# A graph kernel on one core: TensorE picks the rows of 64 of the second stage's edge columns by one-hot matrices

## The chip, the core and the metric

One core of one Trainium2 chip. The time is that of one execution on the device, in microseconds. A kernel is a program for five engines that run side by side and wait for each other on semaphores: TensorE (PE, matmuls and transposes into PSUM), VectorE (DVE), ScalarE (ACT), GpSimd (POOL) and SyncE (SP, which here only starts transfers). SBUF and PSUM are the memories on chip.

## The reference

Two graph layers on x of 6250 nodes x 256 features, over 200,000 edges sorted by `dst`:

```python
h = relu(layernorm(x))
x = x + segment_max(relu((h[dst] - h[src]) @ theta.T + tb + h[src] @ phi.T + pb), dst)   # layer 0
h = relu(layernorm(x))
aggr = segment_sum(edge_weight[:, None] * h[dst], src) + (1 + eps) * h   # edge_row = src, edge_col = dst
h = relu(relu(aggr @ W1 + b1) @ W2 + b2)
x = x + normalize(h) * scale + offset
```

All in fp32. The second layer takes for each edge one row of a table and adds it, weighted, to another node. The kernel multiplies by W1 first, so its table holds `h @ W1` (`table_hw` in DRAM, 49 blocks of 128 nodes).

## The kernel before

The edges lie as 128 partitions x 1563 columns (`CP`), each partition a run of consecutive edges. A **column** k is one edge of every partition. Both layers work in the same way: GpSimd gathers the 128 table rows that a column names, by one indirect transfer per column into a slot of `gring` (16 slots, that is 4 batches of 4 columns); VectorE folds the column into a running state, `sring[k] = sring[k-1] * keep + row` (line 1232, the second layer), where `keep` is 0 at the first edge of a node; SP stores each batch of states to DRAM. At the end the state at each node's last edge is its sum, and a last stage gathers these 49 blocks and finishes the layer.

The order of the program: a first phase normalizes and multiplies all node blocks and stores `table_b` (to about 85 us in the profiled execution); the first stage runs over the 1563 columns and beside it sorts the edges by `src` with a sorting network on VectorE, ScalarE and TensorE (to about 2020 us); a node phase makes `table_hw`, and leaves the same table on chip in `a_sb` (49 blocks of 128 x 256); the second stage runs over the 1563 sorted columns in 392 batches (`NBATCH`); a last phase (from about 4075 us) ends it.

In the second stage the engines do this for batch n, each in its own written order:

- GpSimd (lines 501 to 508): waits until batch n-4 is weighted, then starts four gathers from `table_hw` by the indices `idx1`.
- ScalarE (lines 667 to 677): waits for the gathers of batch n and for the folds of batch n-2, scales the four rows by the edge weights into two banks of PSUM (line 672, `weighted_row`: `swap` for odd batches, `partner` and `side_mm` for even ones), then in four of six batches counts one piece of a search (line 550).
- VectorE (lines 1227 to 1254): waits for `weighted`, folds four columns, and then does an odd piece: `pick_low_of` (line 971), `pick_of` (line 977), the own part `a_sb = a_sb * (1+eps) + b1` of one block (line 1245, `own_made`) or `x_sb + offset` (line 1248).
- TensorE: only the search, which finds for each block of nodes where its last edge lies: 49 x 4 pieces (`find_piece`, line 764), each one fp32 matmul of 512 or 28 columns into `found0` or `found1` in turn; ScalarE counts them.
- SP (lines 397 to 398): stores batch n when it is folded.

`keep0`, `src_i`, and the halves of PSUM named `side_tp` and `partner[:, 0:512]` aren't used in the second stage before the change.

Of the kernel before, what the change touches and what calls it, by code (L numbers as in the profile page):

```python
# [16 lines left out]
GROUP = 7  # L17
RING = 4
RECORDS_AT = 8
LIST_AT = 8  # L20
EDGES_AT = 24
LEAD = 8
# [57 lines left out]
def two_gnn_layers(nc, x, src, dst, edge_weight, theta_w, theta_b, phi_w, phi_b,  # L80
# [21 lines left out]
    TAIL = LEAD + PIECES * len(UNITS)  # L102
    assert D == 2 * P and NB % GROUP == 0 and 0 < NREST and N <= PAD and PAD < 1 << DST_BITS
    assert ENDS[0] % BATCH == 0 and CP <= SC and PFULL == P - 1 and 0 < PREST and TAIL + 2 * BATCH <= CP
    assert 3 * NB + 8 <= len(UNITS) and 6 * NB + 8 <= NBATCH

    RAW = {LEAD + PIECES * (3 * j + 4) + 2: j for j in range(NB)}
    TABLE_COLS = [k for k in range(CP) if k not in RAW]
# [21 lines left out]
    with ctx:  # L130
# [3 lines left out]
        def sem(name):  # L134
            return ctx.enter_context(nc.semaphore(name))
# [70 lines left out]
        weight = valbuf[1 - VALS_AT][:, 0:CP]  # L206
        keep1 = valbuf[VALS_AT][:, 0:CP]

        rows_in = gring[:, 0:2 * RING, :]
        rows_t = gring[:, 2 * RING:4 * RING, :]  # L210
        rows_u = sring[:, 0:2 * RING, :]
# [9 lines left out]
        swap_i = swap[:, :].bitcast(I32)  # L221
        tp = [found0[:, :], found1[:, :]]
        mm = [partner[:, 0:512], partner[:, 512:1024]]

        def weighted_row(n, s):
            banks = (swap[:, 0:512], swap[:, 512:1024]) if n % 2 else (partner[:, 512:1024], side_mm[:, :])
            return banks[s // 2][:, s % 2 * D:(s % 2 + 1) * D]
# [40 lines left out]
            ("comb", "stat", "root", "inverse", "ln", "norm", "turned", "copied", "product", "evac"))  # L268
        n_x, n_scaled, n_out = sem("n0_x"), sem("n1_scaled"), sem("n1_out")
        b2_loaded, b2_split = sem("b2_loaded"), sem("b2_split")  # L270
        weighted, own_made, offset_added = sem("weighted"), sem("own_made"), sem("offset_added")

        block = ctx.enter_context(nc.Block())
# [48 lines left out]

        def landed_upto(n):

            return 16 * sum(len(BATCHES[i]) for i in range(n % SLOTS, n + 1, SLOTS))

        def states_stored(n):

# [81 lines left out]
        def _(pool):  # L410
# [88 lines left out]
                pool.wait_ge(rows_stored[r], 2 * 16 * len(range(r, NP, RING)))  # L499
            pool.wait_ge(n_product[0], NP)  # L500
            for n in range(NBATCH):
                if n >= SLOTS:
                    pool.wait_ge(weighted, n - SLOTS + 1)
                pool.sem_inc(waited, 1)
                for k in BATCHES[n]:
                    pool.indirect_dma_start(  # L506
                        gring[:, k % SPAN, :], None, table_hw,
                        bass.IndirectOffsetOnAxis(ap=idx1[:, k:k + 1], axis=0)).then_inc(gathered[1][n % SLOTS], 16)
# [5 lines left out]
        def _(act):  # L514
# [29 lines left out]
            def count_piece(l, t, m):  # L544

                q = 4 * t + m
                act.wait_ge(row_found[l], q + 1)
                w = PIECE if m < 3 else LAST_PIECE
                piece = found[q % 2][:, 0:w]
                last = act.activation(piece, piece, ACT.Sign, bias=node_half[:, t:t + 1], scale=-1.0,  # L550
                                      accum_out=signs[:, t, m:m + 1])
                if m == 3:
                    last = act.activation(after_row[:, t:t + 1], found[q % 2][:, w:w + 1], ACT.Copy)
                last.then_inc(counted[l], 1)

            def sort_stage(unit):
# [108 lines left out]

            act.wait_ge(list_ready, 1)
            for n in range(NBATCH):
                act.wait_ge(gathered[1][n % SLOTS], landed_upto(n))
                if n >= 2:
                    act.wait_ge(folded[1], BATCHES[n - 2][-1] + 1)  # L670
                for s, k in enumerate(BATCHES[n]):
                    last = act.activation(weighted_row(n, s), gring[:, k % SPAN, :], ACT.Copy,  # L672
                                          scale=weight[:, k:k + 1])
                last.then_inc(weighted, 1)
                t, part = divmod(n, 6)
                if t < NB and 2 <= part < 6:
                    count_piece(1, t, part - 2)
# [26 lines left out]
        def _(pe):  # L704
# [51 lines left out]
            def find_piece(l, t, m):  # L756
                q = 4 * t + m
                if m == 0:
                    pe.wait_ge(picked[l], t + 1)
                if q >= 2:  # L760
                    pe.wait_ge(counted[l], q - 1)
                lo = 1 + m * PIECE
                w = PIECE if m < 3 else LAST_PIECE + 1
                pe.matmul(found[q % 2][:, 0:w], pick[:, t % 2, :], listf[:, lo:lo + w], start=True, stop=True)\  # L764
                    .then_inc(row_found[l], 1)

            def shift_counts(l):

                pe.wait_ge(cum_made[l], 1)
                pe.matmul(found[0][:, 0:NB], below[:, :], cum[:, 1:NB + 1], start=True, stop=False)  # L770
                pe.matmul(found[0][:, 0:NB], wrap[:, :], cum[:, 0:NB], start=False, stop=True).then_inc(cum_shifted[l], 1)
# [77 lines left out]
            pe.wait_ge(n_copied[0], NP)  # L849
            pe.wait_ge(gate_diag[1], 1)  # L850
            pe.matmul(side_tp[:, 0:P], ones[:, :], gate_rows[:, :], start=True, stop=True).then_inc(gate_spread[1], 1)
            for t in range(NB):
                for m in range(4):
                    find_piece(1, t, m)
            shift_counts(1)

            spread_carry(1)
# [21 lines left out]
        def _(dve):  # L879
            chained = [0]  # L880

            def chain(instruction):
                chained[0] += 1
                instruction.then_inc(dve_chain, 1)
                dve.wait_ge(dve_chain, chained[0])
# [339 lines left out]
            for n in range(NBATCH):  # L1225
                if n >= SLOTS:
                    dve.wait_ge(stored[1][n % SLOTS], states_stored(n - SLOTS))
                dve.wait_ge(weighted, n + 1)
                for s, k in enumerate(BATCHES[n]):
                    if k:  # L1230
                        dve.wait_ge(folded[1], k)
                    dve.scalar_tensor_tensor(sring[:, k % SPAN, :], sring[:, (k - 1) % SPAN, :],  # L1232
                                             keep1[:, k:k + 1], weighted_row(n, s), ALU.mult, ALU.add)\
                        .then_inc(folded[1], 1)
                if n == 1:
                    dve.wait_ge(gate_spread[1], 1)
                    dve.tensor_copy(gate_rows[:, :], side_tp[:, 0:P]).then_inc(gate_made[1], 1)
                t, part = divmod(n, 6)
                if t < NB and part == 0:
                    pick_low_of(1, t)  # L1240
                if t < NB and part == 1:
                    pick_of(1, t)
                if t < NB and part == 3:
                    dve.wait_ge(rows_stored[t // 2 % RING], stored_upto(1, t // 2))
                    dve.scalar_tensor_tensor(a_sb[:, t, :], a_sb[:, t, :], eps1[:, 0:1], b1_rows[:, :], ALU.mult, ALU.add)\
                        .then_inc(own_made, 1)
                if t < NB and part == 5:
                    dve.tensor_tensor(x_sb[:, t, :], x_sb[:, t, :], off_rows[:, :], ALU.add).then_inc(offset_added, 1)
                if n == 6 * NB + 2:
                    count_up(1)  # L1250
                if n == 6 * NB + 5:
                    last_edges(1, P * CP)
                if n == 6 * NB + 7:
                    split_b2()

            dve.wait_ge(gate_made[1], 1)
# [62 lines left out]
```

## Time and profile before

| | |
|---|---|
| three runs | 4171.22, 4173.49, 4173.75 us; median 4173.49 |
| the profiled execution | 4168.23 us, span 4166.4 us |
| mean granted TensorE clock | 0.587 of full speed |
| instructions | 23711 |
| GpSimd busy | 3105.8 us (75%) |
| VectorE busy | 2628.4 us (63%) |
| ScalarE busy | 1667.4 us (40%) |
| TensorE busy | 1122.4 us (27%) |
| moved by DMA | 869 MB, 209 GB/s |

The profile's page gives busy times by engine, forty slices of the span, the DMA queues, the chain of work that ended last, and the costliest groups of instructions. Register, branch and semaphore instructions count as idle, so a short pause before each instruction ("issue") is the engine's own. "L506" is line 506. The granted clock is in parts of full speed, 1.00 for 2.4 GHz and 0.50 for 1.2 GHz.

### The profile page before, as it was taken

How to read it: one execution, taken by the hardware profiler on the slowest of the kernel's cores; microseconds unless marked ns; L12 is line 12 of the kernel's file. 1: busy time of each engine (PE TensorE's matmuls, PEld its weight loads, DVE VectorE, ACT ScalarE, POOL GpSimd, SP SyncE). 2: the span in 40 equal slices, each digit the busy share in tenths (PEclk: the TensorE clock that was granted, in tenths of full speed). 3: DMA queues.
4: the chain of work that ended last, by engine and by line, in shares of the span. 5: the costliest groups of instructions: out<-in, count | busy, mean ns of one | idle time of the engine just before them, and what ended most of it. 6: DMA issues, size and time to landing. Idle time of an engine off the chain costs nothing.

```text
span 4166.4 us, 23711 instructions
## 1 busy us (share of the span) xinstructions
PE 1122.4 (27%) x3099; PEld 637.5 (15%) x3099; DVE 2628.4 (63%) x5192; ACT 1667.4 (40%) x3657; POOL 3105.8 (75%) x3252
## 2 busy tenths in 40 slices
PE   5334444444444430000332121212121111000006
PEld 4122222222222220000220000000000000000004
DVE  6998888888888887777754444444444444433337
ACT  4344444444444442222344444444444444333335
POOL 6777777777777777777667777777777777777775
PEclk8556666665665665555665555555555555555558
DMA  8666666666666666666656666666666666666664
GB/s 253 203 214 208 214 209 209 210 213 211 210 213 210 213 214 205 210 204 204 208 181 210 210 208 210 211 211 210 209 209 210 211 211 210 209 209 210 211 210 148
DMA packets 305245, 869.27 MB, mean 209 GB/s; under 512 B 66199, under 2 KB 101182, under 8 KB 305086
## 3 DMA queue, kind: packets, MB, share of 16 engines
q0 software_dynamic: 155328, 424.91, 34.8%
q1 hardware_dynamic: 145981, 439.54, 29.1%
q10 hardware_dynamic: 3776, 3.31, 0.2%
q14 instruction: 134, 1.09, 0.1%
q8 instruction: 26, 0.43, 0.0%
HBM read 436.55 MB, written 430.94 MB: 208 GB/s over the span
## 4 chain that ended last, share of the span: by engine, by line
POOL 50%; issue 27%; DVE 12%; DMA 8%; PE 1%; ACT 1%; SPq 0%; DVEq 0%; POOLq 0%; ACTq 0%
POOL gring L506 33%; POOL gring L464 16%; DMA gring<-table_b,src_i 6%; DVE sring L1141 5%; DVE valbuf L1102 2%; DVE valbuf L1106 1%; DVE swap L1087 1%; PE partner L722 1%; DVE bn L908 1%; DMA table_b<-rows_n 0%; DMA gring<-table_hw,keybuf 0%; POOL gring L489 0%; DMA gring<-states,last_i 0%; DVE sring L1189 0%; SPq L348 0%
## 5 line engine op out<-in xcount | busy, mean ns | idle before, releaser
L506 POOL DMA_INDIRECT gring<-table_hw,keybuf x1563 | 1477.9, 946 | 495.9 <-issue 473.1
L464 POOL DMA_INDIRECT gring<-table_b,src_i x1514 | 1468.4, 970 | 466.0 <-issue 424.7
L1141 DVE SCALAR_TENSOR_TENSOR sring<-sring,keep,gring 128x256 f32<-128x256 f32 x1514 | 724.3, 478 | 298.8 <-DMA gring<-table_b,src_i 274.4
L764 PE MATMUL found<-listf,pick 128*128 128x512 f32 (+1 forms) x784 | 471.8, 742 | 1189.8 <-DVE pick L977 1027.7
L1232 DVE SCALAR_TENSOR_TENSOR sring<-sring,valbuf,swap 128x256 f32<-128x256 f32 x781 | 375.3, 481 | 596.1 <-ACT swap L672 573.1
L672 ACT ACTIVATE swap<-gring,valbuf 128x256 f32<-128x256 f32 x781 | 325.7, 462 | 587.6 <-DMA gring<-table_hw,keybuf 587.5
L1232 DVE SCALAR_TENSOR_TENSOR sring<-sring,valbuf,partner 128x256 f32<-128x256 f32 x392 | 188.3, 480 | 530.9 <-ACT side_mm L672 523.7
L764 PEld LDWEIGHTS found<-listf,pick 128*128 128x128 f32 x784 | 189.8, 274 | 1476.3 <-DVE pick L977 1033.9
L672 ACT ACTIVATE partner<-gring,valbuf 128x256 f32<-128x256 f32 x392 | 171.0, 468 | 599.2 <-DMA gring<-table_hw,keybuf 599.2
L572 ACT ACTIVATE valbuf<-valbuf 128x1664 f32<-128x1664 f32 x171 | 271.7, 1589 | 314.8 <-DVE valbuf L1106 314.6
L568 ACT ACTIVATE partner<-keybuf 128x832 f32<-128x832 f32 (+3 forms) x173 | 148.6, 860 | 504.0 <-DVE keybuf L1096 422.1
L550 ACT ACTIVATE found<-found,node_half 128x512 f32<-128x512 f32 (+1 forms) x392 | 213.4, 544 | 196.2 <-PE found L764 192.6
L1102 DVE COPY_PREDICATED valbuf<-swap,valbuf 128x832 f32<-128x832 int32 (+3 forms) x173 | 226.2, 1309 | 0.0
L1106 DVE COPY_PREDICATED valbuf<-swap,valbuf 128x832 f32<-128x832 int32 (+3 forms) x173 | 225.5, 1305 | 0.0
L717 PE MATMUL found<-ident,sring 128*128 128x128 f32 x298 | 51.6, 298 | 607.6 <-DVE sring L1232 464.9
L1232 DVE SCALAR_TENSOR_TENSOR sring<-sring,valbuf,side_mm 128x256 f32<-128x256 f32 x390 | 187.6, 481 | 13.9
L722 PE MATMUL side_mm<-wb_t,hst 128*128 128x256 f32 x196 | 95.1, 636 | 337.3 <-ACT hst L587 337.3
L1087 DVE TENSOR_TENSOR swap<-keybuf,partner 128x832 f32<-128x832 f32 (+3 forms) x173 | 170.4, 986 | 9.9 <-ACT partner L568 9.7
L1092 DVE TENSOR_TENSOR keybuf<-keybuf,partner 128x832 f32<-128x832 f32 (+3 forms) x173 | 168.8, 977 | 0.0
L1096 DVE TENSOR_TENSOR keybuf<-keybuf,partner 128x832 f32<-128x832 f32 (+3 forms) x173 | 168.8, 976 | 0.0
L672 ACT ACTIVATE side_mm<-gring,valbuf 128x256 f32<-128x256 f32 x390 | 166.8, 457 | 0.0
L807 PE MATMUL partner<-ident,keybuf 128*128 128x128 f32 x286 | 66.2, 407 | 363.7 <-DVE keybuf L1096 362.2
(174 smaller groups left out, 2032.8 us busy)
## 6 DMA issues: line engine op xcount, KB each, us to landing
states<-sring SPq DMA_DIRECT2D x780, 512.0 KB, 3.0
gring<-table_hw,keybuf POOLq DMA_INDIRECT x1563, 3.1
gring<-table_b,src_i POOLq DMA_INDIRECT x1514, 2.9
table_b<-rows_n SPq DMA_DIRECT2D x24, 256.0 KB, 5.6
table_hw<-a_sb SPq DMA_DIRECT2D x24, 256.0 KB, 2.5
out_x<-sring SPq DMA_DIRECT2D x24, 256.0 KB, 2.1
x_sb<-in_x SPq DMA_DIRECT2D x6, 896.0 KB, 14.0
gring<-states,last_i POOLq DMA_INDIRECT x98, 3.2
```

Of the source, the lines that this page charges most:

```text
L464: pool.indirect_dma_start(gring[:, SLOT_OF[k], :], None, table_b, bass.IndirectOffsetOnAxis(ap=src_i[:, k:k + 1], axis=0)).then_inc(gather ...
L506: pool.indirect_dma_start(gring[:, k % SPAN, :], None, table_hw, bass.IndirectOffsetOnAxis(ap=idx1[:, k:k + 1], axis=0)).then_inc(gathered ...
L550: last = act.activation(piece, piece, ACT.Sign, bias=node_half[:, t:t + 1], scale=-1.0, accum_out=signs[:, t, m:m + 1])
L572: act.activation(moved[:, :], vals[:, :], ACT.Copy).then_inc(vals_copied, 1)
L672: last = act.activation(weighted_row(n, s), gring[:, k % SPAN, :], ACT.Copy, scale=weight[:, k:k + 1])
L764: pe.matmul(found[q % 2][:, 0:w], pick[:, t % 2, :], listf[:, lo:lo + w], start=True, stop=True)\
L1087: last = dve.tensor_tensor(scratch(swap, at, width, length), lo, scratch(partner, at, width, length), ALU.is_gt)
L1092: last = dve.tensor_tensor(hi, lo, scratch(partner, at, width, length), ALU.max)
L1102: last = dve.copy_predicated(m_hi, scratch(swap_i, at, width, length), v_lo)
L1106: last = dve.copy_predicated(m_lo, scratch(swap_i, at, width, length), v_hi)
L1141: dve.scalar_tensor_tensor(sring[:, k % SPAN, :], sring[:, (k - 1) % SPAN, :], keep0[:, k:k + 1], row, ALU.add, ALU.max).then_inc(folded[0 ...
L1232: dve.scalar_tensor_tensor(sring[:, k % SPAN, :], sring[:, (k - 1) % SPAN, :], keep1[:, k:k + 1], weighted_row(n, s), ALU.mult, ALU.add)\
```

## The change

Of the 392 batches of the second stage, the 16 batches 20, 40, ..., 320 (`PICKED`) are not gathered. Their rows come from the table on chip: for each of its 49 blocks t, and each of the batch's four columns s, TensorE multiplies a 128x128 one-hot matrix (which node of block t does edge e name) by `a_sb[:, t, :]` and accumulates in PSUM. The 16 **rounds** have 20 batches each: in batch 20r+1 VectorE builds four diagonals of the indices (+0.5), TensorE spreads them over all partitions (one matmul by `ones` into `found0`); in the 17 batches 20r+2 to 20r+18 VectorE compares that with each block's node numbers (2 or 3 blocks a batch, a ring of three one-hot matrices in `src_i`), TensorE multiplies; at batch 20r+20 ScalarE scales the rows out of `side_tp` and `partner` in place of `gring`. Since `found0` is taken, the second layer's search uses `found1` alone. `own_made` changes `a_sb`, so it moves behind the last round, and `count_up`, `last_edges` and `split_b2` move with it.

```diff
+ROUND = 20
+ROUNDS = 16
...
+    PICKED = {ROUND * (r + 1): r for r in range(ROUNDS)}
+    ROUNDS_END = ROUND * ROUNDS + 4
...
+    def picked_blocks(n):
+
+        r, i = divmod(n - 2, ROUND)
+        if not (0 <= r < ROUNDS and i < ROUND - 3):
+            return 0, range(0)
+        return r, range(NB * i // (ROUND - 3), NB * (i + 1) // (ROUND - 3))
...
+        onehot = [src_i[:, 512 * n:512 * (n + 1)].bitcast(F32) for n in range(3)]
+        diag, edge_node = keep0[:, 0:512], keep0[:, 512:512 + BATCH]
...
+        spread_ps = found0
+        picked_ps = [side_tp[:, 0:512], partner[:, 0:512]]
+
+        def picked_row(s):
+            return picked_ps[s // 2][:, s % 2 * D:(s % 2 + 1) * D]
...
             for n in range(NBATCH):
+                if n in PICKED:
+                    continue
                 if n >= SLOTS:
                     pool.wait_ge(weighted, n - SLOTS + 1)
...
             for n in range(NBATCH):
-                act.wait_ge(gathered[1][n % SLOTS], landed_upto(n))
+                if n in PICKED:
+                    act.wait_ge(onehot_used, NB * (PICKED[n] + 1))
+                else:
+                    act.wait_ge(gathered[1][n % SLOTS], landed_upto(n))
                 if n >= 2:
                     act.wait_ge(folded[1], BATCHES[n - 2][-1] + 1)
                 for s, k in enumerate(BATCHES[n]):
-                    last = act.activation(weighted_row(n, s), gring[:, k % SPAN, :], ACT.Copy,
-                                          scale=weight[:, k:k + 1])
+                    row = picked_row(s) if n in PICKED else gring[:, k % SPAN, :]
+                    last = act.activation(weighted_row(n, s), row, ACT.Copy, scale=weight[:, k:k + 1])
...
-                if q >= 2:
+                if l and q:
+                    pe.wait_ge(counted[l], q)
+                elif q >= 2:
                     pe.wait_ge(counted[l], q - 1)
...
-            for t in range(NB):
-                for m in range(4):
+            for n in range(NBATCH):
+                t, m = divmod(n - 1, 6)
+                if 0 <= t < NB and m < 4:
                     find_piece(1, t, m)
+                r, i = divmod(n - 1, ROUND)
+                if i == 0 and r < ROUNDS:
+
+                    pe.wait_ge(diag_made, r + 1)
+                    pe.matmul(spread_ps[:, 0:512], ones[:, :], diag, start=True, stop=True).then_inc(node_spread, 1)
+                r, some = picked_blocks(n)
+                for t in some:
+                    pe.wait_ge(onehot_made, NB * r + t + 1)
+                    if t == 0 and r == 0:
+                        pe.wait_ge(gate_made[1], 1)
+                    elif t == 0:
+                        pe.wait_ge(weighted, ROUND * r + 1)
+                    for s in range(BATCH):
+                        last = pe.matmul(picked_row(s), onehot[(NB * r + t) % 3][:, s * P:(s + 1) * P], a_sb[:, t, :],
+                                         start=(t == 0 and s % 2 == 0), stop=(t == NB - 1 and s % 2 == 1))
+                    last.then_inc(onehot_used, 1)
...
-                if t < NB and part == 3:
+                if t < NB and part == 5:
+                    dve.tensor_tensor(x_sb[:, t, :], x_sb[:, t, :], off_rows[:, :], ALU.add).then_inc(offset_added, 1)
+                r, i = divmod(n - 1, ROUND)
+                if i == 0 and r < ROUNDS:
+                    columns = BATCHES[ROUND * (r + 1)]
+                    chain(dve.tensor_scalar(edge_node, idx1[:, columns[0]:columns[-1] + 1], 0.5, None, ALU.add))
+                    if r:
+                        dve.wait_ge(node_spread, r)
+                    for s in range(BATCH):
+                        last = dve.tensor_scalar(diag[:, s * P:(s + 1) * P], ident[:, :], edge_node[:, s:s + 1], None, ALU.mult)
+                    last.then_inc(diag_made, 1)
+                r, some = picked_blocks(n)
+                for t in some:
+                    q = NB * r + t
+                    if t == 0:
+                        dve.wait_ge(node_spread, r + 1)
+                    if q >= 3:
+                        dve.wait_ge(onehot_used, q - 2)
+                    dve.tensor_scalar(onehot[q % 3], spread_ps[:, 0:512], node_half[:, t:t + 1], None, ALU.is_equal)\
+                        .then_inc(onehot_made, 1)
+                t = n - ROUNDS_END - 6
+                if 0 <= t < NB:
+                    if t == 0:
+                        dve.wait_ge(onehot_used, NB * ROUNDS)
                     dve.wait_ge(rows_stored[t // 2 % RING], stored_upto(1, t // 2))
                     dve.scalar_tensor_tensor(a_sb[:, t, :], a_sb[:, t, :], eps1[:, 0:1], b1_rows[:, :], ALU.mult, ALU.add)\
                         .then_inc(own_made, 1)
```

## Rows read from the trace of the kernel before

**Rows 1.** The page: span, busy time by engine, the chain that ended last.
```profile
span 4166.4 us, 23711 instructions
...
PE 1122.4 (27%) x3099; PEld 637.5 (15%) x3099; DVE 2628.4 (63%) x5192; ACT 1667.4 (40%) x3657; POOL 3105.8 (75%) x3252
...
POOL 50%; issue 27%; DVE 12%; DMA 8%; PE 1%; ACT 1%; SPq 0%; DVEq 0%; POOLq 0%; ACTq 0%
```

**Rows 2.** GpSimd's groups, 2131 to 4069 us: count | busy, mean ns | idle, releasers.
```profile
L506 POOL DMA_INDIRECT gring<-table_hw,keybuf x1549 | 1464.6, 946 | 471.8 <-issue 469.1 <-ACT swap L672 1.5 <-ACT side_mm L672 1.2
```

**Rows 3.** Timeline of the second stage: start us, us, engine, line, instruction [idle before].
```profile
2605.16 1.67 ACT L672 ACTIVATE swap<-gring,valbuf 128x256 f32<-128x256 f32 x4 [3.55 <-DMA gring<-table_hw,keybuf]
2606.12 0.95 POOL L506 DMA_INDIRECT gring<-table_hw,keybuf  x1 [0.30 <-issue]
2606.92 2.03 DVE L1232 SCALAR_TENSOR_TENSOR sring<-sring,valbuf,swap 128x256 f32<-128x256 f32 x4 [2.99 <-ACT swap L672]
2607.37 0.94 POOL L506 DMA_INDIRECT gring<-table_hw,keybuf  x1 [0.30 <-issue]
2608.62 0.95 POOL L506 DMA_INDIRECT gring<-table_hw,keybuf  x1 [0.30 <-issue]
2608.87 0.35 DVE L977 SCALAR_TENSOR_TENSOR pick<-iota_f,high,pick_low 128x128 f32<-128x128 f32 x1
```

**Rows 4.** TensorE's groups by form over the whole span; xcount is records.
```profile
L764 PE MATMUL found<-listf,pick 128*128 128x512 f32 x588 | 433.3, 886 | 1028.0 <-DVE pick L977 1027.7
L722 PE MATMUL partner<-wb_t,gring 128*128 128x256 f32 x392 | 99.7, 400 | 0.0
...
L764 PE MATMUL found<-listf,pick 128*128 128x28 f32 x196 | 44.1, 309 | 161.8 <-ACT found L550 161.7
```

**Rows 5.** Timeline of TensorE at the full clock, node phase and last phase.
```profile
2060.24 1.98 PE L722 MATMUL partner<-wb_t,gring 128*128 128x256 f32 x8
2062.50 1.89 PE L722 MATMUL partner<-wb_t,gring 128*128 128x256 f32 x8
2064.35 0.66 PE L717 MATMUL found<-ident,sring 128*128 128x128 f32 x4
...
4127.35 0.38 PE L722 MATMUL partner<-wa_t,gring 128*128 128x256 f32 x1
```

**Rows 6.** Stretches: start:end, length, busy by engine, granted clock, DMA; and two timeline rows.
```profile
2129.00:2132.00 3.00, 2.80 (x4) 1.18 (x4) 0.44 (x2) 2.00 (x5) 2.29 (x3) 0.50 0.83 274
2133.00:2134.00 1.00, 0.89 (x2) 0.06 (x1) 0.70 (x2) 0.00 (x0) 0.70 (x2) 1.00 0.26 74
...
2129.20 4.70 PE L764 MATMUL found<-listf,pick 128*128 128x512 f32 x6 [14.22 <-DVE pick L977]
...
4087.45 1.11 PE L717 MATMUL found<-ident,sring 128*128 128x128 f32 x4 [1.16 <-DVE sring L1268]
...
4092.00:4093.00 1.00, 1.00 (x8) 0.97 (x7) 0.45 (x1) 0.59 (x2) 0.70 (x2) 0.89 0.33 107
...
4100.00:4105.00 5.00, 5.00 (x29) 3.87 (x29) 5.00 (x19) 4.42 (x11) 3.83 (x4) 1.00 0.53 170
...
4154.00:4156.00 2.00, 0.58 (x4) 0.17 (x2) 1.97 (x7) 1.54 (x4) 0.00 (x0) 1.00 0.26 88
4158.00:4160.00 2.00, 0.00 (x0) 0.00 (x0) 1.52 (x6) 1.51 (x4) 0.00 (x0) 0.50 0.30 104
```

**Rows 7.** VectorE's groups by form: count | busy, mean ns | idle before.
```profile
L1087 DVE TENSOR_TENSOR swap<-keybuf,partner 128x832 f32<-128x832 f32 x105 | 107.2, 1021 | 2.8 <-ACT partner L568 2.8
...
L939 DVE COPY gring<-found 128x512 f32<-128x512 f32 x24 | 16.5, 689 | 1.8 <-PE found L717 1.8
...
L971 DVE TENSOR_SCALAR pick_low<-iota_f,low 128x128 f32<-128x128 f32 x47 | 13.2, 281 | 0.0
```

**Rows 8.** ScalarE's group that reads such a row out of PSUM.
```profile
L587 ACT ACTIVATE hst<-side_tp 128x256 f32<-128x256 f32 x98 | 37.3, 380 | 0.0
```

More of the change, by code:

```diff
@@ L104, in two_gnn_layers @@
     assert ENDS[0] % BATCH == 0 and CP <= SC and PFULL == P - 1 and 0 < PREST and TAIL + 2 * BATCH <= CP
-    assert 3 * NB + 8 <= len(UNITS) and 6 * NB + 8 <= NBATCH
+    assert 3 * NB + 8 <= len(UNITS)
+    PICKED = {ROUND * (r + 1): r for r in range(ROUNDS)}
+    ROUNDS_END = ROUND * ROUNDS + 4
+    assert 6 * NB <= ROUNDS_END and ROUNDS_END + NB + 8 <= NBATCH and ROUND * ROUNDS < ENDS[0] // BATCH
+    def picked_blocks(n):
[3 more added lines that the diff above has]
+        return r, range(NB * i // (ROUND - 3), NB * (i + 1) // (ROUND - 3))
     RAW = {LEAD + PIECES * (3 * j + 4) + 2: j for j in range(NB)}
@@ L270, in two_gnn_layers @@
         b2_loaded, b2_split = sem("b2_loaded"), sem("b2_split")
+        diag_made, node_spread, onehot_made, onehot_used = (sem(n) for n in ("diag_made", "node_spread", "onehot_made", "onehot_used"))
         weighted, own_made, offset_added = sem("weighted"), sem("own_made"), sem("offset_added")
@@ L323, in landed_upto @@
         def landed_upto(n):
-            return 16 * sum(len(BATCHES[i]) for i in range(n % SLOTS, n + 1, SLOTS))
+            return 16 * sum(len(BATCHES[i]) for i in range(n % SLOTS, n + 1, SLOTS) if i not in PICKED)
         def states_stored(n):
@@ L548, in count_piece @@
                 w = PIECE if m < 3 else LAST_PIECE
-                piece = found[q % 2][:, 0:w]
+                bank = found1 if l else found[q % 2]
+                piece = bank[:, 0:w]
                 last = act.activation(piece, piece, ACT.Sign, bias=node_half[:, t:t + 1], scale=-1.0,
@@ L552, in count_piece @@
                 if m == 3:
-                    last = act.activation(after_row[:, t:t + 1], found[q % 2][:, w:w + 1], ACT.Copy)
+                    last = act.activation(after_row[:, t:t + 1], bank[:, w:w + 1], ACT.Copy)
                 last.then_inc(counted[l], 1)
@@ L763, in find_piece @@
                 w = PIECE if m < 3 else LAST_PIECE + 1
-                pe.matmul(found[q % 2][:, 0:w], pick[:, t % 2, :], listf[:, lo:lo + w], start=True, stop=True)\
+                bank = found1 if l else found[q % 2]
+                pe.matmul(bank[:, 0:w], pick[:, t % 2, :], listf[:, lo:lo + w], start=True, stop=True)\
                     .then_inc(row_found[l], 1)
@@ L1246, in _ @@
                         .then_inc(own_made, 1)
-                if t < NB and part == 5:
-                    dve.tensor_tensor(x_sb[:, t, :], x_sb[:, t, :], off_rows[:, :], ALU.add).then_inc(offset_added, 1)
-                if n == 6 * NB + 2:
+                if n == ROUNDS_END + 1:
                     count_up(1)
-                if n == 6 * NB + 5:
+                if n == ROUNDS_END + 3:
                     last_edges(1, P * CP)
-                if n == 6 * NB + 7:
+                if n == ROUNDS_END + 5:
                     split_b2()
```

## The prediction

> **What bounds the kernel now.** I read the page first: busy shares and the chain of what ended last [rows 1]. GpSimd is busy 75% of the span, VectorE 63%, TensorE 27%; half of the chain is GpSimd and another 27% "issue", the pause between GpSimd's instructions. A third of it is line 506, the second stage's gathers. Next I took GpSimd's groups of instructions between 2131 and 4069 us [rows 2]: 1549 gathers, 1464.6 us busy, 471.8 us idle, of which 2.7 us waited for another engine. So one gather costs (1464.6 + 471.8) / 1549 = 1.250 us, a batch of four 5.00 us, and the stage is nothing but 1563 of them. The timeline of two batches [rows 3] shows how the others follow: ScalarE scales four rows in 1.67 us when they land, VectorE folds them in 2.03 us right behind, and both then idle for about 3 us. TensorE has only the pieces of the search.
>
> **What is removed.** 64 of the 1563 gathers: 64 x 1.250 = 80.0 us of GpSimd. The picked batches are 20, 40, ..., 320, so a round of 20 batches needs 19 x 5.00 = 95.0 us of GpSimd where it needed 100.0. If nobody else took longer, the kernel would gain 80 us. The question is what a round costs on TensorE and around it.
>
> **The price of a pick on TensorE.** Each round multiplies 49 blocks by 4 one-hot matrices, 196 fp32 matmuls of 256 columns. Here the count has to be read carefully: line 764 is issued 2 x 49 x 4 = 392 times, and the trace has 588 + 196 = 784 records of it; the products into `partner` by `wb_t` are 2 phases x 49 x 2 = 196 and have 392 [rows 4]. So a fp32 matmul leaves two records. At the full clock eight records behind each other last 1.89 us and one alone 0.38 us [rows 5]: the pitch is (1.89 - 0.38) / 7 = 0.216 us, a matmul 0.43 us, a block of four 1.73 us, and a round 49 x 1.73 = 84.7 us. Weight loads lie under it: each of these matmuls has its own weights too. The Trainium skill (VectorE: DVE Perf Modes, The TRN2 errata — SBUF-src ops pay a fixed extra latency per instruction) prices a matmul at the greater of 60 and 6 + its columns in cycles, here 262 cycles or 0.11 us as an estimate; by that a round would be 21 us and the change would pay. The rows say four times that, and its FP8 and Floating Point Precision page (TensorE Precision Notes) says that true fp32 takes four passes, which the trace agrees with.
>
> **The rest of TensorE's round.** Of the search, 17 x 4/6 = 11.3 pieces fall before the round's last block. Three of four have 512 columns, double the above, 0.86 us; the short one is two records of about 0.11 (its 128-column neighbours in [rows 5]: four in 0.66 us, the last one's tail included). 2.81 us for four, 0.70 each, 7.9 us a round. TensorE's clock: it is 0.50 (1.2 GHz) when TensorE has idled, and rose to 1.00 (2.4 GHz) 3.8 us after the burst at 2129.2 and about 4.7 us into the work from 4087.45; behind the last work at 4154.6 it was down again by 4158 [rows 6]. The picks stop for some 9 us each round (below), so each round starts at half speed: about 4 us that do 2 us of work, 2.0 us lost. While TensorE is continuous (5.00 of 5.00 us) the clock stays at 1.00 [rows 6].
>
> **Who sets the pace inside a round.** TensorE needs 49/17 x 1.73 + 0.47 = 5.45 us per batch with picks, GpSimd 5.00. VectorE makes a one-hot matrix by a compare of 128x512 out of PSUM. The trace has no such compare; nearest is the 512-wide copy out of PSUM, 689 ns, and the compare of 832 into PSUM (1021 ns) bounds it from above [rows 7]; I take 0.69. Per batch 2.03 + 2.88 x 0.72 + 0.18 for its odd pieces = 4.3 us, under 5.45. The new wait on `onehot_used` keeps VectorE at most three blocks ahead; behind it are queued its remaining compares and the next batch's folds, for which ScalarE (two batches on), SP's stores and so GpSimd wait. But three blocks are 5.2 us of TensorE, and VectorE is away for folds and a pick only 2.4 us, so TensorE doesn't starve. It is the bound of the 17 batches, and its lag of 17 x 0.45 = 7.7 us falls on VectorE, then on ScalarE, then through the ring of four slots on GpSimd.
>
> **One round, in order.** First one-hot 0.8 (compare and hand-over); blocks 84.7; pieces 7.9; slow clock 2.0: TensorE ends at 95.4, seen by ScalarE at 95.6. Its wait for the picks holds it there, with batch 20(r+1) and all behind it. Then nothing overlaps with TensorE: ScalarE scales the picked batch, 4 x 0.42 [rows 3] = 1.7, to 97.3 (out of PSUM; line 587 reads such a row in 380 ns [rows 8]); VectorE folds it, 2.1, to 99.4; the next batch's scaling and counting is done by about 99.6, its folds by 101.7; the new diagonal (a small add and 4 x 0.28, the price of `pick_low` [rows 7]) to 103.0; folds of the batch behind it to 105.1; 0.3 for odd pieces. Only then comes the next round's first compare. **P = 105.4 us** where GpSimd alone would need 95.0 and before it was 100.0. The broadcast of the columns by TensorE lies under the last folds.
>
> **The sum.** 16 x 105.4 = 1686; the search ends at batch 292, so the last two rounds have 15 pieces fewer, -10: 1676, against 320 x 5.00 = 1600, +76. Once, at the end, GpSimd stands better: before, it starts batch n+2 about 1 us ahead of the end of batch n's folds [rows 3], now it may start 324 at 97.3 of the last round, 8 us ahead of them: -7. Batches 324 to 391 run at GpSimd's pace as before. Together **+69 us**: 4168.2 + 69 = 4237 for an execution like the profiled one (its span is 4166.4), and as that stood 5.3 under the median, **4242 us** against 4173.5.
>
> **Edits at no cost.** The `own_made` additions (49 x 0.48) and the counts move to batches 325 to 378, where VectorE has 3 us free a batch; there is still room before the end, and without it they would be 24 us. The search's pieces with one bank wait for the count of the piece before, done one batch earlier. The first stage and the last phase keep their instructions.
>
> **Bounds.** Low: clock loss 1.0, short pieces and ScalarE's PSUM reads cheaper by 1.0 together, diagonal 0.2 less: P = 103.2, +34 us. High: a matmul whose first record stands behind a wait opens a gap: the group of eight that begins so takes 1.98 us instead of 1.89 [rows 5]. If each of the 49 blocks paid that 0.09, P = 109.8, +140 us. I take nothing, since in a stream whose one-hots are made ahead the wait is already satisfied.
>
> **Rivals.** (A) *GpSimd stays the bound.* If TensorE with its ends took under 95.0, the gain would be the whole 80 us: 4093. The sign turns at P = 101.1, so at 4.3 us less a round, a record pitch of 0.205 instead of 0.216, or a gap between rounds half as long. For it: the margin is only 4%. Against: the pitch of 0.216 repeats in every group of eight, and every step of the gap waits for the one before. Chance 0.12 for a gain, most of it between 4110 and 4160. By the price of the Trainium skill's VectorE: DVE Perf Modes page, given above, this rival would hold in full. (B) *Every block pays the gap of a wait*: 0.09 x 49 x 16 = 71 more, 4313. Chance 0.12. (C) *The slow clock holds through the rounds*: blocks and pieces twice as long, P = 105.4 + 92.6 - 2.0 = 196, 5690 us. Against it: the continuous work of the last stage stands at 1.00 [rows 6]. Chance 0.02. (D) *VectorE is the bound*: needs compares over 1.1 us; no 512-wide row comes near; 0.03. That the gathers are not left out isn't possible: the loop skips them.
>
> **Chances.** The forecast has 0.66, and 0.05 lies within 0.2% of no change, from a gap between rounds some 4 us shorter. A measurement of this kernel can tell about 0.2% (8 us) from no change: faster 0.12, same 0.05, slower 0.83. The range holds the forecast's bounds and most of (B): 4195 to 4320.
>
> **What the profile after will show.** 1499 gathers at line 506 of 0.946 us, with some 9 us of idle once a round, put down to ScalarE's line 672 or its wait; TensorE continuous for about 95 us at a clock of 1.00, then a hole of some 9 us and a start at 0.50; the period of the diagonal's instructions 105 us; compares of about 0.69 us, late ones waiting for TensorE. Wrong would be: a period of 95 with GpSimd without holes (A), the pitch between blocks over 0.216 (B), a mean clock near 0.5 in the rounds (C), TensorE waiting for one-hots with VectorE over 95% (D).

## The result, and the profile after

| | before | changed |
|---|---|---|
| median | 4173.19 us | 4228.53 us (4226.32 to 4230.31, four runs) |
| the profiled execution, its span | 4168.23, 4166.4 us | 4227.49, 4225.7 us |
| ratio of the changed kernel to before | | 1.0133, 95% interval 1.0116 to 1.0151 |
| mean granted TensorE clock | 0.587 | 0.744 |

The change costs 55 us, 1.3%; forecast were 69. The page of the changed kernel, where [rows 1] stood before:

```profile
span 4225.7 us, 37150 instructions
...
PE 2423.3 (57%) x9403; PEld 1823.9 (43%) x9403; DVE 3176.6 (75%) x6056; ACT 1659.0 (39%) x3657; POOL 3051.7 (72%) x3188
...
PE   5334544435434430000589999999999999980006
...
PEclk8566666666566555555799999999999999995558
...
PE 39%; POOL 21%; issue 16%; DVE 14%; DMA 7%; ACT 2%; SPq 0%; DVEq 0%; ACTq 0%; POOLq 0%
```

GpSimd was half of the chain that ended last; now it is 21%, and TensorE, 1% before, is 39%. In slices 22 to 35 of the forty, inside the rounds, TensorE stands at 9 tenths and more, and its clock too. So the stage has another bound.

GpSimd's gathers and its waits, of the changed kernel (the groups of instructions, then the list of waits: total us, times, longest):

```profile
L533 POOL DMA_INDIRECT gring<-table_hw,keybuf x1499 | 1419.9, 947 | 608.7 <-issue 431.6 <-ACT side_mm L704 95.4 <-ACT swap L704 62.2
```
```profile
POOL gring L533 <- ACT side_mm L704: 95.4, 53, 6.5
DVE src_i L1312 <- PE partner L903: 342.6, 358, 2.0
ACT partner L704 <- PE partner L903: 118.5, 16, 11.3
```

A gather costs what it did in [rows 2]; 64 are gone, 1477.9 - 1419.9 = 58 us of busy time, and "issue" fell from 473.1 to 431.6 us: some 20 us with the gathers that are gone, and the rest because a gather that waits for ScalarE has its pause counted in the wait. Such waits came in with 157.6 us (95.4 + 62.2). Busy and idle together this group took 1477.9 + 495.9 = 1973.8 us before, by the page, and takes 2028.6 now: +54.8, the whole result. Who waits for whom reads as a chain: GpSimd for a free slot, that is for ScalarE; ScalarE for the picks, once a round; VectorE 358 times for TensorE to free a one-hot matrix. For a one-hot matrix the matmuls waited only 12 times, 8.4 us in all:

```profile
PE side_tp L903 <- DVE src_i L1312: 8.4, 12, 0.8
```

The period of a round, from the four instructions of each diagonal (line 1303):

```profile
L1303 DVE TENSOR_SCALAR keep<-ident,keep x64: 274/286/476, 2133.0 to 3699.5; 128x128 f32<-128x128 f32 x64
```

The last of the 64 starts 0.6 us behind its group's first, so fifteen periods last 1565.9 us, **104.4 us each**; GpSimd alone would need 95.0, and 20 batches took 100.0 before. The rounds aren't alike, since 20 batches aren't a multiple of the search's 6: the diagonals' starts give 103.0, 104.8 and 106.2 us in turn, 104.7 on average, and less at the end, where the search is over. One hole between two rounds, in the timeline of the changed kernel (`...` stands for lines left out, here and below):

```profile
2639.28 0.94 POOL L533 DMA_INDIRECT gring<-table_hw,keybuf  x1 [2.40 <-ACT swap L704]
...
2646.32 1.03 PE L903 MATMUL partner<-a_sb,src_i 128*128 128x256 f32 x4
...
2647.18 1.02 PE L798 MATMUL found<-listf,pick 128*128 128x512 f32 x2
2647.38 0.81 ACT L704 ACTIVATE partner<-side_tp,valbuf 128x256 f32<-128x256 f32 x2 [4.40 <-PE partner L903]
2648.11 0.81 ACT L704 ACTIVATE side_mm<-partner,valbuf 128x256 f32<-128x256 f32 x2
...
2649.01 1.00 DVE L1283 SCALAR_TENSOR_TENSOR sring<-sring,valbuf,partner 128x256 f32<-128x256 f32 x2 [4.98 <-ACT side_mm L704]
...
2649.71 0.94 POOL L533 DMA_INDIRECT gring<-table_hw,keybuf  x1 [5.73 <-ACT side_mm L704]
...
2651.27 2.03 DVE L1283 SCALAR_TENSOR_TENSOR sring<-sring,valbuf,swap 128x256 f32<-128x256 f32 x4 [0.22 <-ACT swap L704]
...
2653.75 0.87 DVE L1303 TENSOR_SCALAR keep<-ident,keep 128x128 f32<-128x128 f32 x4
...
2654.68 2.07 PE L894 MATMUL found<-keep,ones 128*128 128x512 f32 x2 [4.60 <-DVE keep L1303]
...
2656.79 1.41 DVE L1312 TENSOR_SCALAR src_i<-found,node_half 128x512 f32<-128x512 f32 x2
...
2657.59 2.08 PE L903 MATMUL side_tp<-a_sb,src_i 128*128 128x256 f32 x4 [0.84 <-DVE src_i L1312]
```

From the last block's end, at 2647.35, to the next round's first block at 2657.6 TensorE does a search piece or two and the spread. ScalarE reads the picks, VectorE folds batch 20, folds batch 21, makes the diagonals, folds batch 22, compares: each behind the other. And GpSimd stood still for 5.73 us, up to 2649.71, and for 2.40 us shortly before that. The same stretch by engine (start:end, length, busy of TensorE, its weight loads, VectorE, ScalarE, GpSimd, then granted clock):

```profile
2644.00:2648.00 4.00, 4.00 (x18) 2.99 (x16) 0.04 (x1) 0.62 (x2) 0.00 (x0) 1.00 0.47 166
2648.00:2652.00 4.00, 0.61 (x3) 0.30 (x2) 2.62 (x6) 4.00 (x14) 1.89 (x2) 1.00 0.11 33
2652.00:2656.00 4.00, 1.32 (x2) 0.50 (x2) 3.82 (x12) 2.75 (x7) 2.88 (x3) 0.63 0.92 324
2656.00:2660.00 4.00, 3.16 (x7) 1.96 (x7) 3.83 (x9) 1.67 (x4) 3.08 (x4) 0.50 0.79 265
2660.00:2664.00 4.00, 4.00 (x13) 3.21 (x12) 1.81 (x4) 0.00 (x0) 3.09 (x4) 0.59 0.74 240
2664.00:2668.00 4.00, 4.00 (x18) 3.16 (x17) 3.25 (x6) 2.33 (x6) 3.09 (x4) 1.00 0.44 110
```

The clock falls in the hole and is back at 1.00 only when the blocks have run for some 6 us here.

### The profile page after: what moved, and what is told of

It reads as the page before. It is cut to its first block, busy times and chain, and to the rows that moved or that the text cites. A ratio compares the mean times of both kernels' runs of the same rounds, so it can differ in the third digit from the quotient of the medians.

```text
span 4225.7 us, 37150 instructions
## 1 busy us (share of the span) xinstructions
PE 2423.3 (57%) x9403; PEld 1823.9 (43%) x9403; DVE 3176.6 (75%) x6056; ACT 1659.0 (39%) x3657; POOL 3051.7 (72%) x3188
## 4 chain that ended last, share of the span: by engine, by line
PE 39%; POOL 21%; issue 16%; DVE 14%; DMA 7%; ACT 2%; SPq 0%; DVEq 0%; ACTq 0%; POOLq 0%
PE side_tp L903 17%; PE partner L903 16%; POOL gring L489 16%; DMA gring<-table_b,src_i 6%; POOL gring L533 6%; DVE sring L1192 5%; PE found L798 3%; DVE valbuf L1153 2%; DVE valbuf L1157 1%; PE partner L753 1%; DVE swap L1138 1%; DVE sring L1283 1%; PE found L894 1%; DVE bn L959 1%; DMA table_b<-rows_n 0%
## 5 line engine op out<-in xcount | busy, mean ns | idle before, releaser
L533 POOL DMA_INDIRECT gring<-table_hw,keybuf x1499 | 1419.9, 947 | 608.7 <-issue 431.6
L1312 DVE TENSOR_SCALAR src_i<-found,node_half 128x512 f32<-128x512 f32 x784 | 578.0, 748 | 350.3 <-PE partner L903 342.6
L903 PE MATMUL side_tp<-a_sb,src_i 128*128 128x256 f32 x3136 | 827.6, 387 | 8.4 <-DVE src_i L1312 8.4
L903 PE MATMUL partner<-a_sb,src_i 128*128 128x256 f32 x3136 | 815.2, 383 | 0.0
L903 PEld LDWEIGHTS side_tp<-a_sb,src_i 128*128 128x128 f32 x3136 | 603.7, 194 | 157.1 <-issue 57.2
L903 PEld LDWEIGHTS partner<-a_sb,src_i 128*128 128x128 f32 x3136 | 603.7, 192 | 84.7
L798 PE MATMUL found<-listf,pick 128*128 128x512 f32 (+1 forms) x784 | 385.1, 600 | 59.6 <-DVE pick L1028 38.9
L753 PE MATMUL side_mm<-wb_t,hst 128*128 128x256 f32 x196 | 96.9, 646 | 337.7 <-ACT hst L615 337.7
L798 PEld LDWEIGHTS found<-listf,pick 128*128 128x128 f32 x784 | 164.6, 227 | 214.8 <-ACT found L578 109.6
L748 PEld LDWEIGHTS found<-ident,sring 128*128 128x128 f32 x298 | 36.7, 151 | 483.9 <-DVE sring L1283 319.0
L1153 DVE COPY_PREDICATED valbuf<-swap,valbuf 128x832 f32<-128x832 int32 (+3 forms) x173 | 226.7, 1311 | 0.0
```

What stands on the lines that cost most here:

```text
L533: pool.indirect_dma_start(gring[:, k % SPAN, :], None, table_hw, bass.IndirectOffsetOnAxis(ap=idx1[:, k:k + 1], axis=0)).then_inc(gathered ...
L798: pe.matmul(bank[:, 0:w], pick[:, t % 2, :], listf[:, lo:lo + w], start=True, stop=True)\
L903: last = pe.matmul(picked_row(s), onehot[(NB * r + t) % 3][:, s * P:(s + 1) * P], a_sb[:, t, :], start=(t == 0 and s % 2 == 0), stop=(t == ...
L1153: last = dve.copy_predicated(m_hi, scratch(swap_i, at, width, length), v_lo)
L1312: dve.tensor_scalar(onehot[q % 3], spread_ps[:, 0:512], node_half[:, t:t + 1], None, ALU.is_equal)\
```

## The experiments

All ratios are to the kernel before, run on the same chip with each group of experiments; a difference from the changed kernel is one of two such ratios. Where the diagonals move, a round is measured at ScalarE instead, from the first read of one round's picks to the next. For the changed kernel this is, with the second of each pair of reads 0.4 us behind the first, (3790.5 - 0.4 - 2230.2) / 15 = 104.0 us:

```profile
L704 ACT ACTIVATE partner<-side_tp,valbuf x32: 439/444/449, 2230.2 to 3790.5; 128x256 f32<-128x256 f32 x32
```

That is less than the 104.4 of the diagonals because it takes in the last round, which has no search.

**One pass instead of four.** Is it TensorE's time at all?

```diff
+        def high_half(view):
+            return view.bitcast(BF16).rearrange("p (d two) -> p d two", two=2)[:, :, 1]
...
-                        last = pe.matmul(picked_row(s), onehot[(NB * r + t) % 3][:, s * P:(s + 1) * P], a_sb[:, t, :],
+                        last = pe.matmul(picked_row(s), high_half(onehot[(NB * r + t) % 3][:, s * P:(s + 1) * P]), high_half(a_sb[:, t, :]),
```

> The changed kernel, but each pick matmul reads only the upper 16 bits of both operands (bf16), so it passes once through TensorE: the 64 picked columns get table rows cut to bf16, the rest is computed as before. Theory (the four passes of fp32, 0.43 us a matmul, make TensorE the bound of a round): a round's blocks fall from 84.7 to about 21 us, VectorE needs 4.3 us per batch, GpSimd's 5.00 us are the bound again, and the 64 gathers left out count in full: 4173 - 80 = 4093 us, one record of about 0.11 us per matmul. Rival, the one-hot matrices or the gap between rounds set the pace (VectorE and its waits): then the period stays over 100 us and the time over 4173. Rival, something outside TensorE slows GpSimd's gathers: over 4110.

Measured: 4085.38 us against 4166.38 before, ratio 0.9807 (0.9790 to 0.9823): -81 us. GpSimd's group and TensorE's timeline in this kernel:

```profile
L536 POOL DMA_INDIRECT gring<-table_hw,keybuf x1499 | 1417.6, 946 | 475.7 <-issue 450.2 <-DMA table_hw<-a_sb 19.4 <-ACT swap L707 3.0
```
```profile
2561.38 0.39 PE L906 MATMUL partner<-a_sb,src_i 128*128 128x256 bf16 x2
2561.60 0.39 PE L906 MATMUL side_tp<-a_sb,src_i 128*128 128x256 bf16 x2
```

One record per matmul, two in 0.22 us, a quarter of the 0.43 us of fp32. GpSimd's waits for ScalarE are down from 157.6 to 3.0 us, the period to 95.0 us, GpSimd's own (picks from 2213.4 to 3638.6), and the 64 gathers count in full. VectorE does the same 784 compares and the same folds behind the same waits, so these are not what binds the changed kernel, and the rival that VectorE is the bound falls.

**The gathers put back.** Is GpSimd off the path in the rounds?

```diff
-            return 16 * sum(len(BATCHES[i]) for i in range(n % SLOTS, n + 1, SLOTS) if i not in PICKED)
+            return 16 * sum(len(BATCHES[i]) for i in range(n % SLOTS, n + 1, SLOTS))
...
-                if n in PICKED:
-                    continue
...
                     act.wait_ge(onehot_used, NB * (PICKED[n] + 1))
-                else:
-                    act.wait_ge(gathered[1][n % SLOTS], landed_upto(n))
+                act.wait_ge(gathered[1][n % SLOTS], landed_upto(n))
```

> The changed kernel, but GpSimd gathers the 64 picked columns as well (the rows land and are not used; ScalarE waits for both). Theory (GpSimd is no longer the bound in the rounds, it needs 100.0 us of 104.4): the 80 us of gathers fit into its holes, 4228 us within 5. Rival, GpSimd still sets the pace and something else made each of its rounds longer: 4228 + 80 = 4308 us.

Measured: 4226.17 us, ratio 1.0139 (1.0122 to 1.0156), where the changed kernel has 1.0133: the 80 us cost nothing. They went into the holes, as its group shows beside the one of the changed kernel:

```profile
L531 POOL DMA_INDIRECT gring<-table_hw,keybuf x1563 | 1480.2, 947 | 551.0 <-issue 454.0 <-ACT side_mm L701 64.7 <-DMA table_hw<-a_sb 19.4
```

Busy and idle together 2031.2 us, against 2028.6 with 64 fewer.

**TensorE kept busy in the hole, first try.**

```diff
+FILL = 8
...
                     last.then_inc(onehot_used, 1)
+                if r < ROUNDS - 1 and NB - 1 in some:
+                    for _ in range(FILL):
+                        pe.matmul(spread_ps[:, 0:512], ones[:, :], a_sb[:, 0:2, :], start=True, stop=True)
```

> The changed kernel, but behind each round's last block (not the sixteenth's) TensorE does 8 needless fp32 matmuls of 512 columns, 6.9 us, into the free bank, so that it isn't idle in the hole between rounds. Theory (each round loses about 2 us to a start at clock 0.50): the clock stays at 1.00 into the next round's blocks, the period falls by 2.0 us, 15 x 2.0 = 30: 4198 us. Rival, the slow start lies under something else (VectorE's folds): 4228 us, same. Rival, the fill delays the spread of the next diagonal: up to 15 x 1 us slower.

Measured: 4273.56 us, ratio 1.0254 (1.0236 to 1.0271): 50 us slower than the changed kernel by the ratios, far over what any of the three expected. The timeline of one of its holes:

```profile
2660.60 7.03 PE L909 MATMUL found<-a_sb,ones 128*128 128x512 f32 x16
...
2667.47 1.02 PE L799 MATMUL found<-listf,pick 128*128 128x512 f32 x2
2668.53 0.66 ACT L579 ACTIVATE found<-found,node_half 128x512 f32<-128x512 f32 x1 [6.18 <-PE found L799]
...
2669.21 1.65 ACT L705 ACTIVATE swap<-gring,valbuf 128x256 f32<-128x256 f32 x4
...
2670.95 2.03 DVE L1287 SCALAR_TENSOR_TENSOR sring<-sring,valbuf,swap 128x256 f32<-128x256 f32 x4 [6.49 <-ACT swap L705]
```

The prediction had the search's pieces among the edits at no cost. A piece stands in TensorE's queue behind the fill; ScalarE's count of it stands ahead of its next scaling; VectorE's folds wait for that. The hole grew by about 6 us in such rounds, and the clock fell all the same behind the fill. That is two rounds of three. In the third the picked batch has no piece of the search, so nothing that others wait for stands behind the fill, and there it pays:

```profile
2449.10 7.03 PE L909 MATMUL found<-a_sb,ones 128*128 128x512 f32 x16
2455.97 1.02 PE L799 MATMUL found<-listf,pick 128*128 128x512 f32 x2
2456.83 1.02 PE L895 MATMUL found<-keep,ones 128*128 128x512 f32 x2
...
2459.09 1.13 PE L904 MATMUL side_tp<-a_sb,src_i 128*128 128x256 f32 x4
```
```profile
2454.00:2458.00 4.00, 3.99 (x10) 1.48 (x10) 3.78 (x13) 1.70 (x5) 2.96 (x4) 1.00 0.92 317
```

The clock stays at 1.00, the spread takes 1.02 us (2.07 in the hole shown of the changed kernel), the hole is 9.0 us where the changed kernel has 10.0 in the same place, and from picks to picks it is 101.4 us against 103.0. So the run shows both a second chain through the hole, by its two bad rounds of three, and a gain of 1.6 us where that chain is absent. It led to the fifth experiment.

**The diagonals earlier.** Is the hole a chain, and on the path? (`spread_at` finds the batches 1, 19, 39, ...)

```diff
-                r, i = divmod(n - 1, ROUND)
-                if i == 0 and r < ROUNDS:
+                r = spread_at(n)
+                if r is not None:
...
-        if not (0 <= r < ROUNDS and i < ROUND - 3):
+        r = (n - 1) // ROUND
+        first = ROUND * r + (1 if r else 2)
+        i, parts = n - first, ROUND * r + ROUND - 1 - first
```

> The changed kernel, but VectorE builds the next round's diagonals two batches earlier, in batch 20r+19 where it waits for the picks, TensorE spreads them right behind the last block, and compares start in batch 20r+21 instead of 20r+22 (49 blocks over 18 batches). Theory (the hole is a chain of ScalarE 1.7, folds 2.1, folds 2.1, diagonals 1.1, folds 2.1): diagonals and one batch's folds leave it, 3.2 us less in each of 15 rounds, less 0.5 for a piece of the search more among the blocks: period 101.5, about 4188 us. Rival, the hole doesn't count since TensorE only catches up later: same as 4228.

Measured: 4171.85 us, ratio 1.0013 (1.0003 to 1.0022), so 1.2% or 50 us less than the changed kernel, where 40 were expected. Its picks, and the hole that stands where the one of the changed kernel was shown:

```profile
L721 ACT ACTIVATE partner<-side_tp,valbuf x32: 439/444/449, 2220.9 to 3730.7; 128x256 f32<-128x256 f32 x32
```
```profile
2626.14 0.81 ACT L721 ACTIVATE partner<-side_tp,valbuf 128x256 f32<-128x256 f32 x2 [4.40 <-PE partner L911]
...
2632.30 1.40 DVE L1302 TENSOR_SCALAR src_i<-found,node_half 128x512 f32<-128x512 f32 x2
```

From picks to picks it is 100.6 us, 3.4 less than 104.0, and 15 x 3.4 = 51 is the whole difference. From picks seen to the next compare it is 6.2 us here, 6.0 on average over the rounds, where the changed kernel has 9.5: also 3.4 to 3.5 less. TensorE's part, from first compare to picks seen, is the same within 0.1 us. So what left the hole left the round. In the rounds before the search ends the average is 101.3, and 101.5 was expected.

**The fill in its right place.**

```diff
+FILL = 4
...
                     find_piece(1, t, m)
+                if n % ROUND == 0 and 0 < n // ROUND < ROUNDS:
+                    for _ in range(FILL):
+                        pe.matmul(spread_ps[:, 0:512], ones[:, :], a_sb[:, 0:2, :], start=True, stop=True)
```

> The changed kernel with a fill of 4 needless fp32 matmuls (3.4 us) in the hole between rounds, this time behind batch 20r+20's piece of the search, so that no piece waits for it. It stands against the run with the fill of 8 ahead of that piece, which was slower: there ScalarE stood behind the piece (its next count is queued ahead of its next scaling). Theory (the slow start costs about 2 us a round, and the earlier fill's loss was the delayed piece): the clock stays at 1.00 into the next blocks, 15 x 2.0 = 30 us less than the changed kernel, 1.3% - 0.7% = 0.6% over the kernel before. Rival, any fill costs more than it brings: 1.3% or more over the kernel before. Rival, the idle 1 to 2 us left between fill, spread and first block lower the clock anyway: 1.3%, no gain.

Measured: 4197.24 us against 4174.56, ratio 1.0055 (1.0038 to 1.0072), 0.78% or 32 us less than the changed kernel; expected 30. Two rows of its timeline and a stretch behind them:

```profile
2644.82 1.13 PE L907 MATMUL side_tp<-a_sb,src_i 128*128 128x256 f32 x4 [1.67 <-DVE src_i L1316]
2645.79 1.03 PE L907 MATMUL partner<-a_sb,src_i 128*128 128x256 f32 x4
```
```profile
2648.00:2652.00 4.00, 4.00 (x18) 3.16 (x17) 3.89 (x8) 2.34 (x6) 2.90 (x4) 1.00 0.74 245
```

A round's first half block lasts 1.13 us here and 2.08 in the changed kernel's timeline above. From picks to picks it is 102.2 us (2223.6 to 3756.4), 1.8 less than in the changed kernel. The fill holds the clock in two rounds of three: in the third it falls all the same, and the spread takes 1.9 to 2.0 us again. Four needless matmuls, 3.4 us a round, bring a gain: the pause that they fill costs TensorE its clock behind it.

**Longer rounds.**

```diff
-ROUND = 20
-ROUNDS = 16
+ROUND = 22
+ROUNDS = 15
```

> The changed kernel with rounds of 22 batches, 15 of them (60 columns picked, blocks spread over 19 batches). Theory (a round costs TensorE's time and the hole, about 104.4 + 1.0 for 1.3 more pieces of the search = 105.4 us, whatever the number of batches): GpSimd needs 21 x 5.00 = 105.0, before it were 110.0, so 15 x 4.6 = 69 us less than the kernel before: ratio 0.983. Rival, each pick is a loss in itself: the time stays near that of the changed kernel, less one sixteenth of its loss: ratio 1.012.

Measured: 4101.55 us, ratio 0.9825 (0.9809 to 0.9842), expected 0.983: **73 us faster than before**, by two constants. The diagonals (2125.7 to 3602.8, fourteen periods) say 105.5 us a round, where GpSimd needs 105.0, and its waits for `swap` are down to 11.0 us:

```profile
L533 POOL DMA_INDIRECT gring<-table_hw,keybuf x1503 | 1422.9, 947 | 480.0 <-issue 438.9 <-DMA table_hw<-a_sb 20.1 <-ACT swap L704 11.0
```

The 60 gathers left out are 75 us of GpSimd, and nearly all of it came. A pick is no loss in itself. It costs TensorE a fixed amount, and is a loss only where the round has less time than that.

**The hole closed.** As with the diagonals earlier, and the first three compares of a round stand ahead of the folds of the picked batch, the blocks ahead of that batch's piece on TensorE; then the same with rounds of 21 batches. With `AHEAD = 3` the blocks 0 to 2 are compared and multiplied at n = 20, 40, ...; with `AHEAD = 0` this is the kernel with the diagonals earlier.

```diff
             for n in range(NBATCH):
+                compare_blocks(*ahead_blocks(n))
                 if n >= SLOTS:
                     dve.wait_ge(stored[1][n % SLOTS], states_stored(n - SLOTS))
...
+            for n in range(NBATCH):
+                pick_blocks(*ahead_blocks(n))
```

> As the run with the diagonals made earlier, and VectorE also compares the next round's first three blocks before it folds the picked batch, so that TensorE goes on as soon as ScalarE has read the picks. Rounds of 20. Theory: the hole shrinks to about 1.9 us and the clock doesn't fall: 84.7 + 9.3 for the search + 0.9 for the spread + 1.9 = 96.8 us against GpSimd's 95.0 and 100.0 before: 16 x 3.2 + some 15 = 66 us less than before, ratio 0.984. Rival, the pieces of the search queued around the picks hold ScalarE as in the first fill: ratio over 0.99.

> The same with rounds of 21 batches, 16 of them (64 columns); the own parts are added two a batch so that they end in time. Theory: a round costs TensorE 97.3 us and GpSimd 20 x 5.00 = 100.0, so GpSimd is the bound again and the 64 gathers count in full: 80 us less than before, ratio 0.981. Rival, TensorE still binds: ratio 0.985 or more.

Measured: 4118.13 us, ratio 0.9865 (0.9848 to 0.9881), and 4095.78 us, ratio 0.9810 (0.9793 to 0.9826). A stretch of 1400 us of the first kernel's rounds, with the granted clock at 1.00 throughout, and its picks:

```profile
2200.00:3600.00 1400.00, 1374.66 (x6071) 1143.26 (x6070) 1078.29 (x2079) 587.01 (x1577) 1040.10 (x1098) 1.00 0.65 212
```
```profile
L721 ACT ACTIVATE partner<-side_tp,valbuf x32: 438/444/450, 2225.4 to 3672.2; 128x256 f32<-128x256 f32 x32
```

From picks to picks it is 95.5, 97.8 and 97.8 us in turn before the search ends, 97.0 on average, where 96.8 was worked out, and 96.4 over all fifteen. The next compare starts 0.9 to 1.7 us after the picks are seen. In the second kernel it is 100.1 us from picks to picks (2229.8 to 3731.0), GpSimd's own 100.0. The first ratio was to be 0.984: I had added 15 us that come once (GpSimd's lead at the end, and two rounds with less search). 16 x 3.0 = 48 of the measured 56 us are the rounds, so some 8 of the 15 came; that a GpSimd with rounds of 97.0 against its 95.0 has little lead to gain is my reading, not measured apart. The second expectation held: GpSimd's waits for ScalarE were gone but for single ones,

```profile
L550 POOL DMA_INDIRECT gring<-table_hw,keybuf x1499 | 1422.7, 949 | 476.1 <-issue 443.6 <-DMA table_hw<-a_sb 19.4 <-ACT swap L721 7.6
```

and with all four passes kept it is as fast as the one-pass kernel (0.9810 and 0.9807). It has the lowest median of the kernels here that multiply in fp32, and beats both kernels; from the longer rounds (0.9825) its interval doesn't separate it.

## Why the prediction was right, and where its sizes were off

- **GpSimd's price** of 1.250 us a gather, 80 us in all: shown by the one-pass kernel, -81.
- **The price of a pick.** The two records per fp32 matmul were the step on which the sign hung. In the changed kernel the next matmul starts 0.86 us after a half block of four records (2646.32 to 2647.18 above): 0.216 a record, as forecast. The Trainium skill's price of 6 cycles and the columns (VectorE: DVE Perf Modes, The TRN2 errata — SBUF-src ops pay a fixed extra latency per instruction), 0.11 us as an estimate, fits the bf16 matmuls, two in 0.22 us, and not the fp32 ones of 0.43; the four passes of the Trainium skill's FP8 and Floating Point Precision page (TensorE Precision Notes) fit those.
- **TensorE's part of a round**, first compare to picks seen: forecast 95.6. It is 93.2, 95.3 and 96.9 us in the three kinds of rounds, 95.1 on average; the round shown has 95.3 (2552.1 to 2647.4). Between first and last block stand 7, 8 or 9 long pieces of the search and 3, 2 or 3 short ones, 10.7 on average, where 11.3 were counted: about 7.4 us instead of 7.9.
- **The hole**, picks seen to the next compare: forecast 9.8, measured 9.4 in the one shown (2647.38 to 2656.79) and 9.5 on average. ScalarE's four rows took 1.54 us instead of 1.7, the diagonals 1.07 instead of 1.3. That it counts in full was shown by making the diagonals earlier. The broadcast of the columns was to lie under the last folds; at half clock it just does, it ends at 2656.75 and the compare starts at 2656.79.
- **The slow start**: forecast 2.0 us a round. The late fill gave back 32 us over 15 rounds by the times, 2.1 each, and 1.8 by its periods, though it held the clock in only two rounds of three.
- **The round**: forecast 105.4, measured 104.7 while the search runs. This is the term that was too large, by 0.7: nearly 0.5 in TensorE's part and nearly 0.3 in the hole. The 104.4 of the diagonals takes in a round near the end that has less search, and this the sum had counted apart, with its -10. Sixteen times 0.7 us is 11 of the 14 us by which the sum missed. With 104.7 in it the sum gives 16 x 4.7 - 10 - 7 = 58 us, and 55 were measured; the -10 and the -7 were not measured apart.
- **GpSimd's idle time** was to be some 9 us once a round. It is 157.6 us over 98 waits, 9.9 a round, in several pieces: in the round shown 2.40 us and then 5.73.
- **VectorE's compare** takes 748 ns, not 689. It changed nothing, since VectorE had time to wait for TensorE before 358 of the 784.
- **Rivals.** (A), GpSimd stays the bound: no; it waited 157.6 us for ScalarE, and 64 gathers more cost nothing. The point of no change was put at a round of 101.1 us; the kernel with 101.3 came out at 1.0013, where the sum would give 4 us or 1.0009, and the one with 97.0 at 0.9865. (B), a gap at each block: no; the half blocks follow each other at 0.86, and of 784 blocks 12 waited for their one-hot matrices. (C), slow clock: in the rounds it was 1.00 but for the starts. (D), VectorE the bound: refuted by the one-pass kernel.

## What to carry to other kernels

Work moved from the bound engine to an idle one has to fit into the time that the bound engine still needs, and that time shrinks by the very work moved: here 95.1 us for the matmuls and what stands among them, and 9.5 us of serial handover, against 95.0. Before moving it, write out one period of the loop with every engine's in-order queue and look for the stretch in which nothing overlaps: that stretch, not the share of busy time, decided the sign. Shortening it (prepare the next round ahead of the wait, not behind it) turned +1.3% into +0.1% and then -1.35%, stretching the period by two batches turned it into -1.75%, and both together, with one batch more, into -1.9%. Count the records of a matmul against the loop's own count before using a mean duration.

## What the runs showed that I had not expected

- Useless matmuls can pay: 3.4 us of them in a 10 us pause gave 2.1 us back each round, and twice as many, one place further ahead in the queue, cost 3.4 us a round on average. In its rounds where a small matmul that another engine waits for stood behind them they cost about 6 us, in the others they gained 1.6 to 1.8.
- 80 us of gathers more or less made no difference once TensorE was the bound (1.0139 and 1.0133), though GpSimd is still busy 72% of the span, far more than TensorE's 57%.
